# Order and queue of the first loads in an eight-core transformer tower

### What is the reference?

```python
patches = patchify(x, 16)                     # 64 images x 36 patches x 768
tok = patches @ W_emb + b_emb                 # 768 -> 192
tok = concat([cls_token, tok]) + pos_embedding
tok = concat([cls_tok, tok])                  # 38 tokens an image
# layer 0: attention with 12 heads; its result needs sums over the
# 50257 x 192 table wte (the "table": 30 chunks and a tail)
# layers 1 to 3: attention or a state-space block, and experts
```

### What does the change do?

SyncE now issues the embedding weights, the patches, and then the stream of the table. The six other first loads (four small rows, `select38` and the constants `resident`) are issued by ScalarE at the start of its program, ahead of its `credits`. Sizes: weights 576 KB, patches 912 KB, `resident` 178 KB, `select38` 45.1 KB, the four rows 27.8, 27.0, 0.8 and 0.8 KB. The semaphores and what waits for them stay the same.

```diff
--- before.py
+++ after.py
@@ -2579,13 +2579,7 @@
         @block.sync
         def _(sp):
             sp.dma_start(w_emb, t_in["w_emb"]).then_inc(load_early, 16)
-            sp.dma_start(select38, t_in["select38"]).then_inc(load_early, 16)
-            sp.dma_start(rows_a[0:1, :], t_in["cls_tok"]).then_inc(load_early, 16)
-            sp.dma_start(rows_a[1:SEQ, :], t_in["pos"]).then_inc(load_early, 16)
-            sp.dma_start(rows_b[1:2, :], t_in["cls_token"]).then_inc(load_early, 16)
-            sp.dma_start(rows_b[2:SEQ, :], t_in["b_emb"].broadcast_to([SEQ - 2, DIM])).then_inc(load_early, 16)
             sp.dma_start(patches, t_in["patches"]).then_inc(load_early, 16)
-            sp.dma_start(blobs["resident"][:, :], t_in["resident"]).then_inc(load_resident, 16)
             stream(sp)
             rows = out.rearrange("i s e -> (i s) e")
             sp.wait_ge(cnt("final").sem, cnt("final").done(TILES - 1))
@@ -2628,6 +2622,12 @@
 
         @block.scalar
         def _(act):
+            act.dma_start(rows_a[0:1, :], t_in["cls_tok"]).then_inc(load_early, 16)
+            act.dma_start(rows_a[1:SEQ, :], t_in["pos"]).then_inc(load_early, 16)
+            act.dma_start(rows_b[1:2, :], t_in["cls_token"]).then_inc(load_early, 16)
+            act.dma_start(rows_b[2:SEQ, :], t_in["b_emb"].broadcast_to([SEQ - 2, DIM])).then_inc(load_early, 16)
+            act.dma_start(select38, t_in["select38"]).then_inc(load_early, 16)
+            act.dma_start(blobs["resident"][:, :], t_in["resident"]).then_inc(load_resident, 16)
             ch = Chain(act, chains["act"])
             stage = Stages(act)
             credits(act, "act")
```

### What does the profiler show before the change?

How to read it: one execution, slowest core, us unless ns; L and a number is a source line. 1 busy time by engine, 2 the same in 40 slices (tenths; PEclk the granted TensorE clock), 3 DMA queues, 4 the chain that set the end, 5 groups by cost and what they waited for, 6 DMA issues and landing times.

```text
span 634.1 us, 9109 instructions; the slowest of 8 cores (628.9 to 634.1 us)
## 1 busy us (share of the span) xinstructions
PE 524.9 (83%) x3306; PEld 405.6 (64%) x3306; DVE 445.8 (70%) x818; ACT 333.7 (53%) x691; POOL 117.9 (19%) x144
## 2 busy tenths in 40 slices
PE   3645588359998999897777787997999999989996
PEld 2313367125667999855566543996578856679995
DVE  1468877565757998758699976576586355589985
ACT  1565772613467686457655621653254444677771
POOL 0000000021600000044367713001263215000000
PEclk9956599768998999996567789999899999999999
DMA  8999999999200444400000000596000000004200
GB/s 270 334 340 343 345 339 346 346 334 329 77 2 2 175 175 168 180 2 1 0 1 1 1 0 1 173 303 223 0 1 3 2 1 1 1 0 176 87 1 16
DMA packets 9422, 80.82 MB, mean 127 GB/s; under 512 B 1281, under 2 KB 1826, under 8 KB 2466
## 3 DMA queue, kind: packets, MB, share of 16 engines
q1 hardware_dynamic: 9378, 80.23, 37.0%
HBM read 80.00 MB, written 0.23 MB: 127 GB/s over the span
## 4 chain that ended last, share of the span: by engine, by line
PE 56%; DVE 25%; DMA 5%; ACT 5%; issue 4%; DVEq 1%; POOL 1%; SPq 1%; ACTq 1%; PEldq 0%; POOLq 0%; PEld 0%
PE bank L1615 9%; PE bank L1581 9%; PE bank L308 6%; DMA slot<-in_wte 4%; DVE arena L2530 3%; PE bank L1261 3%; DVE wte_parts L482 3%; PE bank L703 2%; PE bank L692 2%; PE bank L1858 2%; DVE arena L2518 1%; PE bank L669 1%; PE bank L1854 1%; PE bank L1869 1%; DVEq L2567 1%
## 5 line engine op out<-in xcount | busy, mean ns | idle before, releaser
L308 PE MATMUL bank<-resident 128*128 128x512 bf16 (+1 forms) x355 | 92.2, 393 | 16.2 <-POOL rounded L2155 9.3
L1615 PE MATMUL bank<-split_mem 128*128 128x304 f32 x480 | 75.1, 306 | 7.1 <-DVE split_mem L1736 3.8
L1581 PE MATMUL bank<-split_mem 128*128 128x304 f32 x480 | 76.0, 307 | 1.0 <-ACT wide L1658 1.0
L1615 PEld LDWEIGHTS bank<-split_mem 128*128 128x128 f32 x480 | 70.0, 192 | 8.2 <-issue 4.3
L1581 PEld LDWEIGHTS bank<-split_mem 128*128 128x128 f32 x480 | 70.2, 191 | 1.8 <-ACT wide L1658 1.5
L308 PEld LDWEIGHTS bank<-resident 128*128 128x128 bf16 x355 | 33.4, 102 | 56.6 <-issue 11.1
L461 ACT ACTIVATE slot<-slot 128x896 f32<-128x896 f32 x45 | 42.1, 938 | 8.0 <-DMA slot<-in_wte 8.0
L1736 DVE TENSOR_TENSOR split_mem<-wide,split_mem 128x608 fp32r<-128x608 f32 x48 | 37.9, 790 | 10.6 <-ACT split_mem L1647 10.0
L482 DVE TENSOR_REDUCE wte_parts<-slot 128x3 f32<-128x2688 f32 x12 | 35.3, 2948 | 13.2 <-DMA slot<-in_wte 13.1
L2169 POOL TENSOR_TENSOR arena<-arena 128x608 f32<-128x608 f32 x24 | 35.7, 1487 | 24.9 <-DVE arena L2518 15.5
L2530 DVE TENSOR_TENSOR_SCAN arena<-arena,bank 128x304 f32<-128x304 f32 x48 | 35.0, 771 | 4.0 <-ACT arena L2405 2.1
(11 more groups left out here) (381 smaller groups left out, 1164.3 us busy)
## 6 DMA issues: line engine op xcount, KB each, us to landing
slot<-in_wte SPq DMA_DIRECT2D x27, 1344.0 KB, 14.8
slot<-in_experts SPq DMA_DIRECT2D x24, 1344.0 KB, 7.4
late<-in_late SPq DMA_DIRECT2D x1, 3360.0 KB, 27.1
late<-in_wo SPq DMA_DIRECT2D x1, 1728.0 KB, 14.8
slot<-in_wte SPq DMA_DIRECT2D x3, 448.0 KB, 9.2
rest<-in_rest SPq DMA_DIRECT2D x1, 1281.0 KB, 12.6
arena<-in_patches SPq DMA_DIRECT2D x1, 912.0 KB
arena<-in_w_emb SPq DMA_DIRECT2D x1, 576.0 KB
```

The source lines that it names most:

```text
L308: nc.tensor.matmul(bank[:, b, first:], constants[:, 0:P], constants[:, first:], start=True, stop=True)
L1581: last = nc.tensor.matmul(bank[:, n % 4, 0:TOKENS], r32(w), r32(x), start=(i == 0), stop=(i == len(pairs) - 1))
L1615: last = nc.tensor.matmul(bank[:, y, 0:TOKENS], r32(w2[:, f, own:own + P]), r32(x), start=(e == 0 and f == 0 and i in (0, 3)), stop=(e == ...
```

### What were the times without the change?

| What | Value |
|---|---|
| time, median of 3 runs | 636.64 us (635.25 to 640.21) |
| time of the profiled execution | 635.86 us |
| its span, slowest core (core 4) | 634.1 us |
| spans of the 8 cores | 628.9 to 634.1 us |
| busy TensorE, VectorE, ScalarE | 524.9, 445.8, 333.7 us |
| moved by the DMA engines | 80.82 MB, mean 127 GB/s |
| chain that ended last: TensorE, VectorE, DMA, ScalarE | 56%, 25%, 5%, 5% |

### What was predicted before the run?

The prediction took the stream of the table to bound the start; with the embedding's delay absorbed and the 1.3 us from the filled traffic hole kept, 636.6 - 1.3 = 635.3 us, range 632.5 to 638.5.

### Faster or slower?

The kernel now needs 2.0% more time.

| What | Before | After |
|---|---|---|
| time, median of 4 runs each | 635.97 us | 650.19 us (647.39 to 652.71) |
| ratio of the times | | 1.0203, 95% interval 1.0169 to 1.0238 |
| profiled execution: time, span of its slowest core | 635.86, 634.1 us | 649.39, 647.4 us |
| spans of the 8 cores | 628.9 to 634.1 us | 636.9 to 647.4 us |
| VectorE adds the small rows (start, median of the 8 cores) | 10.6 us | 25.0 us |

The change made the kernel 2.0% slower. In some executions of any of these kernels the cores of one die or of both had a lower granted clock and the time was some per cent longer; the times and ratios here are those of the others.

The account below looks back on a forecast made before the run.

Parts of the forecast that it names:

- The stream of the table bounds the start: From 12 to 129 us DMA engines stay busy at 340 GB/s; the end moves only as the table's last chunk lands earlier.
- The hole in the traffic at the small loads: From 4 to 6 us DMA moved 118 GB/s instead of 340; filling it with patches and table wins 1.3 us.
- ScalarE's six issues: Ahead of ScalarE's credits, at most 0.36 us each, 2.2 us in all; the embedding may start up to 2.2 us later.
- A delay of the embedding is absorbed by the wait for the table: The embedding's chain has slack at the table wait at 86.27 us, so most likely its delay vanishes and 1.3 us is kept.
- The 14.77 us on which the slack was put: Wait for the table at 86.27 us in the chain of waits, taken as slack for a later embedding.
- The strongest way to a slower kernel: Table slots freed 2.2 us later empty the DMA queue before a late chunk; the delay reaches the end, 638.8 us.

### Why was the prediction wrong?

The main cause of the measured 2.0% (650.19 us against 635.97): on a second queue beside the stream of the table, each small row of the first loads waits for one large row of the table on the same DMA engine, and the loads of 37 and 38 rows put all of their rows on one engine and on two. The small loads landed at 25.0 us instead of 10.6 us (medians of the cores), the embedding and the attention behind it started 14 us late, the five slots of the table stayed full, and between 20 and 80 us the DMA engines of the slowest core moved 257 GB/s instead of 342. Shown by: the same new order on one queue costs nothing (ratio 1.0016, 0.9980 to 1.0053); two queues with the table held back until the small loads are in have them at 11.0 us; table rows of half the size cut the last stretch, the last eight rows of `resident`, from 4.7 to 2.0 us, and their distance in a turn from 0.45 to 0.26 us; cutting the loads so that they spread over all engines takes the ratio down to 1.0046. The trace names no engine of a packet, but the arrivals show the uneven spread: on the slowest core 14 of the 16 increments for `resident` were in by 18.5 us, the other two at 22.4 and 30.4, and with the loads cut the last five came within 1.8 us on every core. Open is why the loads, cut in this way, still needed until 14.5 and 19.3 us.

Point by point:

- **The stream of the table bounds the start.** Right for the kernel before, whose DMA engines moved 340 GB/s from 12 to 129 us. That the end moves as the table does was right too: 11.7 of the 14.2 us were there when the table's sum was complete, at 144.6 us instead of 132.9. But in the changed kernel the stream in turn waited for the engines that empty its slots.
- **The hole in the traffic at the small loads (118 GB/s from 4 to 6 us) is filled by patches and table, for 1.3 us.** This step failed, twice. First, it took for granted that the small loads, once on another queue, run beside the stream at no cost to themselves. They share the same DMA engines with it; they no longer stood in front of the table but in turns with it, and needed until 25.0 us. Second, there was no 1.3 us to have: with the new order on one queue, so without that loss, the rate over the first 10 us was 221 GB/s instead of 210, worth 0.3 us, and the time was the same.
- **ScalarE's six issues, at most 0.36 us each, delay the embedding by up to 2.2 us.** They took longer, 2.9 us (0.74 to 3.63), and cost nothing: VectorE's clearing started at 6.77 us before and after, released by TensorE. With nine issues it started at 7.51 us, released by ScalarE.
- **A delay of the embedding is absorbed by the wait for the table.** Right for the size it was said of, and wrong for the size that came. The 14.77 us on which the slack was put is no idle time: it is the way of a load from its issue to its landing, and the issue itself waits until VectorE has emptied a slot. Between the medians of the cores this load was issued 14.3 us later (101.2 instead of 86.9) and took 2.7 us less (13.5 instead of 16.1); only these 2.7 us were absorbed. The table shows all kernels by the start of VectorE's addition (medians of the eight cores):

| Kernel | addition | table's sum complete | time |
|---|---|---|---|
| before | 10.6 | 132.9 | 635.97 us |
| the change, table held back | 11.0 | 136.7 | 641.15 us |
| new order, one queue | 11.4 | 132.3 | ratio 1.0016 |
| only `resident` on ScalarE's queue | 12.4 | 131.9 | 634.87 us |
| small loads cut to spread over the engines | 14.5 | 133.4 | ratio 1.0046 |
| first table rows of half the size | 20.0 | 139.2 | 644.59 us |
| only the rows and `select38` on ScalarE's queue | 23.2 | 142.9 | ratio 1.0165 |
| the change | 25.0 | 144.6 | ratio 1.0203 |

  The times of 641.15, 634.87 and 644.59 us are of one execution each. Up to 12.4 us nothing is lost, other than in the kernel that holds the table back and so starts it late. From 14.5 us on, each microsecond of delay moves the end of the table's sum by about one: (144.6 - 133.4) / (25.0 - 14.5) = 1.07.
- **The strongest way to a slower kernel, 638.8 us.** Its mechanism, slots freed late and the DMA queue empty before a chunk, is the one that occurred. Its size was taken from ScalarE's issues (2.2 us), where the delay was 14.4 us (25.0 - 10.6), and so its time was 11 us short.

### What carries over to other kernels?

A second queue is not a second path: small loads that the start of the work waits for should be issued ahead of a deep stream on the stream's own queue, or be in before the stream begins if that costs less. If they must run beside a stream, count rows on the busiest DMA engine, not bytes, and give them a row count with a large divisor up to 16.

### What did the runs show of the hardware?

- The last 8 rows of 1424 bytes on ScalarE's queue took 4.7 us beside table rows of 10752 bytes and 2.0 us beside rows of half that (medians over the cores), with 0.45 and 0.26 us from row to row where a table row stood between, though a row alone takes 0.06 us in the packet records.
- Of the 16 increments for `resident` (128 rows) 14 arrived by 18.5 us on every core of the changed kernel, the other two at 20.4 to 23.2 and 27.7 to 31.8 us: a load is as late as the last of its engines. Alone on ScalarE's queue, beside the same stream, `resident` was in at 7.9 us.
- ScalarE's queue carried 274 packets for 241 rows; cut into nine loads, 322; with `resident` alone, 144; with the rows and `select38` alone, 130. Each is the sum of the rows and, for each load, the largest divisor up to 16 of its rows.
- 279 KB beside 1.5 MB of weights and patches were in by 11.4 us (median), beside the stream of the table only at 30.3 us, at the same issue times.
